# Attention block on one core: softmax sums handled by DMA and GpSimd, output product on padded halves

**Profiler page.** The page is one execution under the profiler, slowest core; times in us unless marked ns, Lnnn a source line. Parts: engine busy times, 40 slices in busy tenths (PEclk is TensorE's granted clock), DMA queues, the critical chain, the costliest instruction groups (busy, mean ns, idle before and its releaser), DMA issues.

```text
span 475.9 us, 15147 instructions
## 1 busy us (share of the span) xinstructions
PE 424.3 (89%) x5006; PEld 175.7 (37%) x5006; DVE 405.0 (85%) x651; ACT 369.3 (78%) x814; POOL 314.4 (66%) x404
## 2 busy tenths in 40 slices
PE   2578988998999999999999899999999999999982
PEld 1243433433434343333433343434334344333331
DVE  5898999998898899888999889888989999999412
ACT  3787687888787878887878878887888888888870
POOL 5799594766677776766676667776677767633333
PEclk9985599999999999999999999999999999999996
DMA  7950513124141415141322414141415142320000
GB/s 207 269 176 2 156 56 115 57 68 134 60 135 54 127 33 155 45 150 49 113 86 68 132 55 133 45 131 35 155 45 155 47 128 76 90 59 13 13 12 22
DMA packets 69177, 43.60 MB, mean 92 GB/s; under 512 B 3731, under 2 KB 65686, under 8 KB 69142
## 3 DMA queue, kind: packets, MB, share of 16 engines
q1 hardware_dynamic: 68614, 42.88, 29.6%
q10 hardware_dynamic: 528, 0.26, 0.2%
HBM read 21.89 MB, written 17.30 MB: 82 GB/s over the span
## 4 chain that ended last, share of the span: by engine, by line
PE 55%; DVE 18%; ACT 11%; issue 9%; SPq 2%; DMA 2%; ACTq 1%; POOL 1%; DVEq 0%; POOLq 0%
PE ps_values L1078 17%; PE ps_cols L1047 16%; ACT probs L658 9%; DVE maxima L894 8%; PE ps_side L1103 5%; PE ps_side L1108 5%; PE ps_side L1148 4%; PE ps_side L1120 4%; PE ps_side L1142 2%; DVE inverse L904 2%; DVE largest L794 2%; PE ps_rows L1021 2%; DVE heads L910 2%; DMA xg<-in_L_attn_x 2%; DVE stats L760 1%
## 5 line engine op out<-in xcount | busy, mean ns | idle before, releaser
L894 DVE TENSOR_REDUCE maxima<-ps_rows 128x4 f16<-128x1024 f32 x256 | 308.6, 1227 | 26.0 <-PE ps_rows L1021 22.8
L658 ACT ACTIVATE probs<-ps_cols 128x512 f32<-128x512 f32 x512 | 278.3, 599 | 50.6 <-PE ps_cols L1047 48.2
L1078 PE MATMUL ps_values<-probs,v_pad 128*32 128x256 f32 x2048 | 163.8, 392 | 4.3 <-ACT valuesT L705 1.3
L1047 PE MATMUL ps_cols<-q_stack,k_stack 32*128 32x256 f16 x1024 | 135.7, 274 | 14.7 <-DVE maxima L894 5.0
L1021 PE MATMUL ps_rows<-k_stack,q_stack 32*128 32x256 f16 x1024 | 135.6, 281 | 1.7 <-DVE maxima L894 1.7
L565 POOL TENSOR_SCALAR x_magic<-x_magic 128x256 f32<-128x256 f32 x32 | 12.9, 404 | 104.4 <-DVE x_magic L943 55.4
L1047 PEld LDWEIGHTS ps_cols<-q_stack,k_stack 32*128 32x128 f16 x1024 | 41.6, 92 | 102.6 <-ACT probs L658 63.0
L1078 PEld LDWEIGHTS ps_values<-probs,v_pad 128*32 128x32 f32 x2048 | 41.2, 108 | 60.2 <-issue 59.4
L512 POOL TENSOR_TENSOR turned<-turned,table 128x512 f32<-128x512 f32 x32 | 40.8, 1274 | 6.2 <-ACT turned L676 5.8
L676 ACT ACTIVATE turned<-ps_side,bias_cols 128x256 f32<-128x256 f32 x64 | 30.2, 472 | 16.7 <-PE ps_side L1103 15.8
L1021 PEld LDWEIGHTS ps_rows<-k_stack,q_stack 32*128 32x128 f16 x1024 | 40.5, 93 | 5.9 <-issue 3.5
(11 more groups left out here) (104 smaller groups left out, 446.1 us busy)
## 6 DMA issues: line engine op xcount, KB each, us to landing
q_stack<-scratch_q SPq DMA_DIRECT2D x32, 256.0 KB, 3.3
k_stack<-scratch_k SPq DMA_DIRECT2D x32, 256.0 KB, 4.0
scratch_q<-parts SPq DMA_DIRECT2D x16, 256.0 KB, 2.5
scratch_k<-parts SPq DMA_DIRECT2D x16, 256.0 KB, 2.5
out<-result SPq DMA_DIRECT2D x32, 128.0 KB, 1.8
xc<-xnT SPq DMA_DIRECT2D x14, 256.0 KB, 2.4
scratch_q<-parts SPq DMA_DIRECT2D x16, 128.0 KB, 2.2
scratch_k<-parts SPq DMA_DIRECT2D x16, 128.0 KB, 2.2
```

Source lines behind the costliest of these rows:

```text
L658: nc.scalar.activation(probs[:, h % 8, :], ps_cols[:, h % 2, :], ACT.Exp, scale=SCALE)\
L894: v.tensor_reduce(to, ps_rows[u % 2][:], AX.X, ALU.max, negate=True).then_inc(rows_reduced, 1)
L1047: ins = mm(ps_cols[:, j, kt * SEQ:(kt + 1) * SEQ], k_stack[rows, buf, t, kt * P:(kt + 1) * P], q_stack[rows, buf, t, :], start=True, stop= ...
L1078: ins = mm(ps_values[32 * j:32 * j + 32, g * SEQ:(g + 1) * SEQ], v_pad[:, buf, kt, h, :], probs[:, h % 8, kt * SEQ:(kt + 1) * SEQ], start= ...
```

**Timings so far.**

| what | value |
|---|---|
| three runs, median (lowest to highest) | 477.18 us (477.05 to 483.57) |
| the profiled execution, its time / its span | 477.68 us / 475.9 us |
| TensorE: matmuls busy | 424.3 us (89%) |
| VectorE busy | 405.0 us (85%) |
| ScalarE busy | 369.3 us (78%) |
| GpSimd busy | 314.4 us (66%) |
| mean granted TensorE clock | 0.965 of full speed |
| chain of waits, shares of the span | PE 55%, DVE 18%, ACT 11%, issue 9%, DMA 2% |
| start of two output products, one batch apart | 252.13 us and 265.07 us |

**Computes.**

```python
B, S, D = x.shape                      # 32, 256, 128
xn = layernorm(x)
q, k, v = rope(xn @ Wq.T + bq), rope(xn @ Wk.T + bk), xn @ Wv.T + bv   # 16 heads of 8
scores = einsum('bhqd,bhkd->bhqk', q, k) / sqrt(8)
vals   = einsum('bhqk,bhkd->bhqd', softmax(scores), v)
attn   = vals.reshape(B, S, D) @ Wo.T + bo
ffn    = bf16(fp8(xn) @ fp8(Wf).T * (x_scale * w_scale) + bf)
out    = x + attn + ffn
```

**Patch.** Before, the values of a batch were transposed (turn_values, four TensorE transposes), VectorE took the reciprocals of the sums and multiplied, two more transposes turned the heads back (turn_heads), ScalarE copied them, and the output product followed. After, the values stay as they are, with two buffers. A DMA gathers the sums, 8 rows of 512, to 128x32, VectorE inverts them, a DMA stores them to DRAM, and a third one loads them with each row repeated over 16 partitions. GpSimd multiplies 128x512 values by these factors. The output weights are padded to the layout of the values, so that the output product is two accumulated matmuls for each half of the rows where it was one. The output moves from step 2 to step 6, and other side jobs move to steps that came free.

```diff
-EVEN = {1: ("turn_heads", -2), 2: ("out", -2), 3: ("k0", 4), 4: ("turn_maxima", 1), 5: ("turn_values", -1),
-        6: ("k1", 4)}
-ODD = {0: ("v0", 1), 1: ("turn_heads", -2), 2: ("out", -2), 3: ("v1", 1), 4: ("turn_maxima", 1),
-       5: ("turn_values", -1), 6: ("q0", 5), 7: ("q1", 5)}
+EVEN = {0: ("k0", 4), 2: ("k1", 4), 4: ("turn_maxima", 1), 6: ("out", -2)}
+ODD = {0: ("v0", 1), 1: ("v1", 1), 4: ("turn_maxima", 1), 5: ("q0", 5), 6: ("out", -2), 7: ("q1", 5)}
-              (0, 1): ("pair", 14), (0, 2): ("q0", 4), (0, 3): ("q1", 4), (0, 5): ("k0", 4), (0, 7): ("pair", 15),
-              (1, 1): ("weight8", 0), (1, 2): ("largest_x", 0)}
+              (0, 1): ("pair", 14), (0, 2): ("q0", 4), (0, 3): ("q1", 4), (0, 5): ("k0", 4), (0, 6): ("k1", 4),
+              (0, 7): ("pair", 15), (1, 1): ("weight8", 0), (1, 2): ("largest_x", 0), (1, 3): ("v1", 2)}
...
+            def gather_sums(it, k):
+
+
+                if exists(it, k):
+                    sp.wait_ge(values_copied, batch(it, k) + 1)
+                    pass_wait(sp, sp_passed)
+                    if due(count := batch(it, k)):
+                        sp.wait_ge(sums_inverted, count)
+                        pass_wait(sp, sp_passed)
+                    sp.dma_start(sums[:], valuesT[HEAD:P:16, k % 2].rearrange("r (c w) -> r c w", w=32))\
+                      .then_inc(sums_gathered, 16)
+
+            def store_inverse(it, k):
+                if exists(it, k):
+                    sp.wait_ge(sums_inverted, batch(it, k) + 1)
+                    pass_wait(sp, sp_passed)
+                    if due(count := batch(it, k) * 16):
+                        sp.wait_ge(factor_loaded, count)
+                        pass_wait(sp, sp_passed)
+                    sp.dma_start(scratch_inverse.rearrange("r (c w) -> (r c) w", w=32), inverse[:])\
+                      .then_inc(inverse_stored, 16)
+
+            def load_factor(it, k):
+
+
+                if exists(it, k):
+                    sp.wait_ge(inverse_stored, (batch(it, k) + 1) * 16)
+                    pass_wait(sp, sp_passed)
+                    if due(count := batch(it, k)):
+                        sp.wait_ge(heads_ready, count)
+                        pass_wait(sp, sp_passed)
+                    src = scratch_inverse.rearrange("r (one w) -> r one w", one=1).to_broadcast([8, 16, 2 * SEQ])
+                    sp.dma_start(factor[:], src).then_inc(factor_loaded, 16)
...
+                    gather_sums(it, k - 2)
                     if not (isinstance(it, int) and batch(it, k) == 0):
                         load_xc(it, k + 4)
                     store_parts(1, it, k + 2)
                     if not (isinstance(it, int) and batch(it, k) == 0):
                         load_shift(it, k)
-                    store_result(it, k - 3)
+                    store_inverse(it, k - 2)
+                    store_result(it, k - 4)
+                    load_factor(it, k - 2)
                     load_stacks(it, k + 2)
                     load_stacks(it, k + 3)
+                    gather_sums(it, k - 1)
                     if isinstance(it, int) and batch(it, k) == 0:
                         load_shift(it, k + 1)
                         store_parts(0, it, k + 4)
                     else:
                         store_parts(0, it, k + 4)
                         load_shift(it, k + 1)
-                    store_result(it, k - 2)
+                    store_inverse(it, k - 1)
+                    store_result(it, k - 3)
+                    load_factor(it, k - 1)
...
+            gather_sums(ROUNDS, -2)
+            store_inverse(ROUNDS, -2)
+            store_result(ROUNDS, -4)
+            load_factor(ROUNDS, -2)
+            gather_sums(ROUNDS, -1)
+            store_inverse(ROUNDS, -1)
+            load_factor(ROUNDS, -1)
...
-                    if due(count := side("out", it, k - 1)):
+                    if due(count := side("out", it, k - 2)):
                         pool.wait_ge(side_read, count)
                     bias = bo_rows[:].rearrange("p (one d) -> p one d", one=1).to_broadcast([P, 2, P])
                     rows = xg[:, bass.ds(batch(it, k) * 2, 2), :]
-                    g.tensor_tensor(x_bias[:], rows, bias, ALU.add).then_inc(x_bias_ready, 1)
+                    g.tensor_tensor(x_bias[:, k % 2], rows, bias, ALU.add).then_inc(x_bias_ready, 1)
...
+            def scale_heads(it, k):
+
+                if exists(it, k):
+                    pool.wait_ge(factor_loaded, (batch(it, k) + 1) * 16)
+                    pool.wait_ge(values_copied, batch(it, k) + 1)
+
+                    if due(count := side("out", it, k - 1)):
+                        pool.wait_ge(side_written, count)
+                    g.tensor_tensor(headsT[:], valuesT[:, k % 2], factor[:], ALU.mult).then_inc(heads_ready, 1)
...
-                    finish(it, k - 2)
+                    scale_heads(it, k - 2)
+                    finish(it, k - 3)
+                    quantise(it, k - 1)
                     add_bias(it, k - 1)
-                    quantise(it, k - 1)
+            scale_heads(ROUNDS, -2)
+            finish(ROUNDS, -3)
             quantise(ROUNDS, -1)
+            add_bias(ROUNDS, -1)
             finish(ROUNDS, -2)
-            add_bias(ROUNDS, -1)
+            scale_heads(ROUNDS, -1)
             finish(ROUNDS, -1)
...
-                if name not in ("q0", "q1", "k0", "k1", "v0", "v1", "turn_maxima", "turn_heads") or not exists(it, j):
+                if name not in ("q0", "q1", "k0", "k1", "v0", "v1", "turn_maxima") or not exists(it, j):
...
-                elif name == "turn_heads":
-
-                    if due(count := side("out", it, j - 1)):
-                        act.wait_ge(side_written, count)
-                    ins = nc.scalar.copy(headsT[:], ps_side[:, 0:SEQ])
...
-                    if due(count := side("turn_values", it, k - 1)):
-                        act.wait_ge(side_written, count)
-                    nc.scalar.copy(valuesT[:], ps_values[:]).then_inc(values_copied, 1)
+                    if due(count := batch(it, k) - 1):
+                        act.wait_ge(heads_ready, count)
+                    nc.scalar.copy(valuesT[:, k % 2], ps_values[:]).then_inc(values_copied, 1)
...
-                    to = dst[:, 64 * g:64 * g + 64].rearrange("p (j e d) -> p j e d", e=2, j=4)
+                    to = dst[:, g, :].rearrange("p (j e c) -> p j e c", e=2, j=4)[:, :, :, 0:HEAD]
                     ins = v.tensor_copy(to, src[:, 64 * g:64 * g + 64].rearrange("p (e j d) -> p j e d", e=2, j=4))
...
-                if name == "turn_values":
-                    groups = ps_side[:].rearrange("p (h c) -> p h c", c=16)
-                    v.reciprocal(inverse[:], groups[:, :, 8]).then_inc(sums_inverted, 1)
-                    dve.wait_ge(sums_inverted, batch(it, j) + 1)
-
-                    if due(count := side("turn_heads", it, j - 1)):
-                        dve.wait_ge(side_written, count)
-                    factor = inverse[:].rearrange("p (h one) -> p h one", one=1).to_broadcast([P, 32, HEAD])
-                    ins = v.tensor_tensor(heads[:].rearrange("p (h d) -> p h d", d=HEAD), groups[:, :, 0:HEAD],
-                                          factor, ALU.mult)
-                elif name in ("largest_w", "largest_x"):
+                if name in ("largest_w", "largest_x"):
...
-                    ins = v.tensor_tensor(attn[:], both[:, 0], x_bias[:], ALU.add)
+                    ins = v.tensor_tensor(attn[:], both[:, 0], x_bias[:, j % 2], ALU.add)
...
+            def invert_sums(it, k):
+
+
+                if exists(it, k):
+                    dve.wait_ge(sums_gathered, (batch(it, k) + 1) * 16)
+                    if due(count := batch(it, k) * 16):
+                        dve.wait_ge(inverse_stored, count)
+                    v.reciprocal(inverse[:], sums[:]).then_inc(sums_inverted, 1)
...
                     if s == 5:
+                        invert_sums(it, k - 1)
                         scale_x8(it, k - 1)
...
-                elif name == "turn_values":
-                    pe.wait_ge(values_copied, batch(it, j) + 1)
-                    for g in range(2):
-                        for half in range(2):
-                            to = (2 * half + g) * P
-                            ins = nc.tensor.transpose(ps_side[:, to:to + P],
-                                                      valuesT[:, g * SEQ + half * P:g * SEQ + (half + 1) * P], ident)
...
-                elif name == "turn_heads":
-                    pe.wait_ge(side_read, side("turn_values", it, j))
                     for half in range(2):
-                        ins = nc.tensor.transpose(ps_side[:, half * P:(half + 1) * P],
-                                                  heads[:, half * P:(half + 1) * P], ident)
+                        ins = mm(ps_side[:, P:2 * P], bias_cols[:, 2 + half, 2:3].to_broadcast([P, P]), woT[:, half, :],
```

(80 more changed lines are left out.)

**Outcome.** The edit cost 4.0% of the run time.

| kernel | runs | median (lowest to highest) | ratio to the kernel before, 95% interval |
|---|---|---|---|
| before | 4 | 477.3 us (477.05 to 483.57) | |
| changed | 4 | 497.59 us (495.58 to 500.57) | 1.040 (1.030 to 1.050) |

The account below looks back on a forecast made before the run. The prediction took the kernel, where the change acts, to be bound by TensorE and VectorE in turn. From 477 us it took off 19 for the loop and added 6 for the end: 464 us, range 450 to 482.

Parts of the forecast that it names:

- the three new DMAs have about half a batch of slack each and stay off the chain in the loop: Loop over the batches: the new transfers have about half a batch of slack each, so cost nothing until the end.
- The rival: In-order SyncE queue: waits for reciprocal and store make stacks 1 us late every batch; about 496 us; slower by over 2%: 0.15.
- the forecast of 464: Whole kernel: 477 less 19 us in the loop plus 6 us at the end, 464 us.
- the gain of 19 us: Loop over the batches: 0.6 us saved a batch, 19 us in all.
- The forecast of 0.6 us a batch: Chain of each batch: 1.2 us saved at most, 0.6 taken, since freed TensorE time becomes waiting for maxima.
- the pieces of the chain that go away: Each batch: transposes, reciprocal and multiplication, 1.77 us, with hand-overs about 1.9 us; the doubled output product adds 0.64 us.
- The end: After the loop: three unhidden transfers plus GpSimd's 1.27 us product, less the removed 1.9 us, add about 6 us.

**Why the prediction was wrong.**

**The main cause.** The changed kernel is slower because the loads of the stacks, which TensorE needs for the scores of a later pair of batches, land late. TensorE stood still for k_stack in 13 stalls, 17.9 us (one of 1.0 us before), and its mean granted clock fell from 0.965 to 0.939. The new store of the inverses, the wait for its landing and the 256 KB factor load stand right ahead of the stacks in the in-order SyncE queue, and the factor load then shares the DMA engines with them. With this load cut from 256 to 64 KB, at the same place, with the same waits and all side jobs of the changed kernel, the time fell from 497.6 to 476.7 us: the whole loss. From the other side, with the store, the wait and the 256 KB load alone put into the kernel before, it took 515.1 instead of 477.5 us. That is more than the change costs, but there the chain of waits comes into the queue by another way, a side job which the change moved to an earlier step; so this run shows that the transfers stall TensorE, and not how much they cost in the changed kernel.

**The step that failed** was "the three new DMAs have about half a batch of slack each and stay off the chain in the loop". I asked whether the factors would come in time for the output, and they do: GpSimd waits for them only after 430 us, 16.2 us in six waits. The question that mattered was what stands behind them in the queue. From the store of the cut parts to the first stack load the queue takes 6.39 us (4.74 before), and the first k_stack of a pair then flies 4.5 us (3.3 before). GpSimd's addition of the bias, which stood in idle time before and now stands ahead of the cut, adds 0.72 us. That is some 3.5 us more on the way from GpSimd's quantising to the scores of a later pair, and the kernel before had about 0.9 us free between the landing of a k_stack and the first scores that need it.

**The rival was right in the place, and its sum by luck.** The prediction named, as the strongest way to the other side, the stacks behind the reciprocal and the store, with 496 us; the measured time is 497.6, and slower by over 2% had a chance of 0.15. But the 496 us were the forecast of 464 with 1 us for each of 32 batches. The loss comes in 14 pairs of batches, and the gain of 19 us that the 464 holds wasn't there. The queue hardly waited for the reciprocal, 3.2 us in the whole run, and with the wait for the newest store taken away the kernel still took 488.3 us. What the prediction left out was the traffic: it spoke of the queue's waiting, but the larger part came from the 256 KB on the DMA engines, seen in the landing of a pair's first k_stack, 3.2 us with 64 KB ahead of it and 4.5 us with 256 KB. The Trainium skill (DMA: Bandwidth & Descriptors, "Issuing engines are not separate DMA queues") says that all DMAs run on the same 16 engines and interleave, whoever issues them. By that rule another issuing engine would not have spared the stacks this traffic; no run here issued the load from another engine.

**Why the smaller load gave back 21 us.** The 1.25 us by which the first k_stack of a pair lands earlier would be 17 us in 14 pairs if nothing were free. The stalls in the loop fell by 12 us, from 16.9 to 4.7. Most of the rest fits the clock. With two levels, a mean of 0.939 over 495.2 us is 60 us at the lower one (2 x 0.061 x 495.2), against 33 us before and 32 with the smaller load; eight value matmuls take 1.01 us there instead of 0.57. In the changed kernel the clock fell in or right after six of the loop's 12 stalls. Two of these, of 1.08 and 1.41 us, made batches of 14.7 and 15.0 us, where two stalls of like length at the full clock, 1.24 and 1.34 us, made 13.9 and 13.5 us. So a fall cost some 1.2 us, and six about 7 us, an estimate from these four batches; no run held the clock while the stalls stayed. The Trainium skill (TensorE: Matmul & The Clock Gate, "HAM oscillation — how this bites in real kernels") describes a loop in which a wait for a DMA sends the matmuls behind it to the low clock; the trace agrees in six stalls of 12.

**The gain was over-sized.** The forecast of 0.6 us a batch rested on the pieces of the chain that go away. With the broadcast load cut to 64 KB, its wait for the newest store taken away and the bias put back, few stalls are left, and then the 31 steps from the first to the last batch took 386.8 us instead of 392.6, 0.19 us a batch. The waits of TensorE's weight loads for ScalarE's exponentials grew from 63.0 to 84.3 us in that run, and VectorE's for scores from 22.8 to 39.6: most of what was freed became waiting. Which engine sets the pace then is open. The kernel as a whole took 472.7 us, 4.8 less than the kernel before.

**The end** was forecast at 6 us and cost 2.8: from the last copy of the values to the end it takes 16.2 us, and took 13.4.

**What to carry to other kernels.**

Before a transfer goes into an in-order queue, look at what is issued behind it and which loop that belongs to, not only at when its own result is needed. A queue that issues for only half of the time (49% here, between 100 and 400 us) can still be on the loop that sets the pace, and a broadcast load is charged for the bytes it writes and not for the 16 KB it repeats: with 256 KB, right ahead of loads on that loop, it cost 21 us more than with 64 KB. A median over all loads of one name can hide the load that counts: here only the first of each pair was waited for. Read the free time of such a loop up to the first instruction behind the wait (0.9 us here, where 2 had been read), or measure it by adding to the loop.

**What the runs showed of the hardware.**

A stall can cost more than itself: in or right after six of 12 stalls, of 1.1 to 2.8 us each, the granted clock fell to 0.50; after the other six, of 0.5 to 1.3 us, it stayed at 1.00. A wait for a landing can be nearly free: of the store's 1.45 us only 0.37 us showed in the queue, since it issued other transfers meanwhile, each taking 0.34 to 0.65 us of the queue's time. The factor load repeats its rows over 16 partitions, and it moves what it writes: the DMA packets of a run carry 53.04 MB with 256 KB of it in a batch and 46.76 MB with 64 KB, 0.2 MB less in each of 32 batches.
